# Layer-0 sliding attention: banded row scores, scores computed turned, and the small branch scaled on GpSimd

## The edit

The sliding branch is computed for all 16 heads at once in one PSUM tile of four banks, `wide_ps`. First come row scores of the band only: a block of 32 queries against 64 keys, 64 small products per sequence, each on 8 rows and 32 columns of the array. One reduction over 128x1024 gives the negated row maxima, written into the free ninth row of each query slot (the padded keys hold 1.0 there). The queries are turned a second time, with the maxima in them, and scores are computed again, turned, so that two exponentials of 128x1024 leave the probabilities ready for the value product; the turning and the copies of the probabilities are gone. kT is no longer block-diagonal and is copied once, by ScalarE. The scaling of the small branch's probabilities moves from VectorE to GpSimd. The orders of all four engines change: `normalise` and `small_out` stay one sequence behind, `norm_x` goes two behind, and `compressed` moves to the head of the body.

```diff
-        qT = sb("qT", [P, GROUPS, P])
-        kT = sb("kT", [P, GROUPS, GROUP, P])
+        qT, q2T = sb("qT", [P, GROUPS, P]), sb("q2T", [P, GROUPS, P])
+        kT = sb("kT", [P, GROUPS, WINDOW + P])
-        nmax = sb("nmax", [P, GROUPS, GROUP])
-        probs = sb("probs", [P, GROUPS, GROUP, P])
-        pT = sb("pT", [P, 2, GROUP, P])
+        probs = sb("probs", [P, GROUP, GROUPS, P])
         oTp = sb("oTp", [P, GROUPS, P])
...
-                     "smallT_ps smallT_ready gate_in gate_exp own_var own_qkv own_norm own_res own_ck own_choose own_bd own_in "
+                     "smallT_ps smallT_ready small_factor gate_in gate_exp own_var own_qkv own_norm own_res own_ck own_choose own_bd own_in "
                      "own_out own_gate")
-        scored, maxed, exped = sp_.unit_sems("scored"), sp_.unit_sems("maxed"), sp_.unit_sems("exped")
...
+            def small_scaled(b):
+                pool.wait_ge(s.small_factor, b + 1)
+                for n, part in enumerate((slice(0, COMP), slice(COMP, SMALL))):
+                    last = pool.tensor_tensor(small[:, :, part], small[:, :, part],
+                                              spread(small_den[:, n], 2, part.stop - part.start), ALU.mult)
+                last.then_inc(s.small_ready, 1)
...
+                if not first:
+                    small_scaled(b - 1)
                 block_diagonal(b)
                 if not first:
...
+            def score(b):
                 pe.wait_ge(s.qT_ready, b + 1)
                 pe.wait_ge(s.kT_ready, b + 1)
+                pe.wait_ge(s.oT_out, b)
+                for n in range(GROUP):
+                    pe.matmul(wide_ps[:, n, 0:GROUPS * 2 * WINDOW].rearrange("p (g k) -> p g k", g=GROUPS), G.ident_bf[:],
+                              spread(G.band_mask[:, 0:2 * WINDOW], 1, GROUPS), start=True, stop=False, skip_group_check=True)
+                for g in range(GROUPS):
+                    for turn in range(GROUP):
+                        for n in range(GROUP):
+                            i = (n + turn) % GROUP
+                            mm = pe.matmul(wide_ps[lane(i), n, g * 2 * WINDOW:(g + 1) * 2 * WINDOW], qT[lane(n, HD), g, lane(i)],
+                                           kT[lane(n, HD), g, i * WINDOW:(i + 2) * WINDOW], start=False, stop=True, skip_group_check=True)
+                mm.then_inc(s.scored, 1)
+            def turn_shifted(b):
+                pe.wait_ge(s.maxed, b + 1)
+                for g in range(GROUPS):
+                    mm = pe.transpose(in_ps[:, g * P:(g + 1) * P], chunk(qk_pad[:, 0], g), G.ident[:])
+                mm.then_inc(s.q2_ps, 1)
+            def score_turned(b):
+                for n in range(GROUP):
+                    pe.matmul(wide_ps[:, n, :], G.window_mask[:], spread(G.ident_bf[:], 1, GROUPS), start=True, stop=False,
+                              skip_group_check=True)
+                pe.wait_ge(s.q2_ready, b + 1)
+                for g in range(GROUPS):
+                    for n in range(GROUP):
+                        mm = pe.matmul(wide_ps[:, n, g * P:(g + 1) * P], kT[lane(n), g, WINDOW:], q2T[lane(n), g, :],
+                                       start=False, stop=True, skip_group_check=True)
+                mm.then_inc(s.scoredT, 1)
+            def mix(b):
                 pe.wait_ge(s.v_ready, b + 1)
+                pe.wait_ge(s.exped, 2 * (b + 1))
+                for g in range(GROUPS):
+                    for n in range(GROUP):
+                        mm = pe.matmul(wide_ps[lane(n), 0, g * P:(g + 1) * P], v_aug[:, g * GROUP + n, :], probs[:, n, g, :],
+                                       start=True, stop=True, skip_group_check=True)
+                mm.then_inc(s.mixed, 1)
...
                 for g in range(GROUPS):
-                    mm = pe.matmul(small_ps[:, g * P:(g + 1) * P], qT[:, g, :], ks_bd[:, g, :, :].rearrange("p j k -> p (j k)"),
+                    mm = pe.matmul(small_ps[:, g * P:(g + 1) * P], q2T[:, g, :], ks_bd[:, g, :, :].rearrange("p j k -> p (j k)"),
                                    start=False, stop=True, skip_group_check=True)
...
             def body(b, first, last):
-                score(b, 0)
+                score(b)
                 importance(b)
                 if not first:
-                    pv(b - 1, 2)
-                    turn_p(b - 1, 3)
+                    turn_back(b - 1)
+                turn_shifted(b)
+                score_turned(b)
                 if not last:
                     turn_x(b + 1)
-                score(b, 1)
-                if not first:
-                    pv(b - 1, 3)
                 pick(b)
                 if not last:
                     project(b + 1)
-                turn_p(b, 0)
-                score(b, 2)
-                if not first:
-                    turn_back(b - 1)
-                pv(b, 0)
-                turn_p(b, 1)
                 if not first:
                     turn_small(b - 1)
-                score(b, 3)
-                score_small(b)
+                mix(b)
+                if not first:
+                    turn_o(b - 1)
                 if not last:
                     turn_q(b + 1)
-                if not first:
-                    turn_o(b - 1)
-                pv(b, 1)
-                if not last:
                     turn_k(b + 1)
+                score_small(b)
                 if not first:
                     out_project(b - 1)
-                turn_p(b, 2)
                 if not last:
                     compress(b + 1)
...
+            def kT_out(b):
                 act.wait_ge(s.kT_ps, b + 1)
-                for j in range(GROUP):
-                    rows = slice(j * SLOT, (j + 1) * SLOT)
-                    last = act.copy(kT[rows, GROUPS // 2:, j, :], pick_ps[rows, 0:2 * P].rearrange("p (g t) -> p g t", t=P))
-                last.then_inc(s.kT_ready, 1)
+                act.copy(kT[:, :, WINDOW:], pick_ps[:].rearrange("p (g t) -> p g t", t=P)).then_inc(s.kT_ready, 1)
+            def q2_out(b):
+                act.wait_ge(s.q2_ps, b + 1)
+                act.copy(q2T[:].rearrange("p g t -> p (g t)"), in_ps[:]).then_inc(s.q2_ready, 1)
...
+            def exps(b, half):
+                act.wait_ge(s.scoredT, b + 1)
+                banks = slice(half * GROUP // 2, (half + 1) * GROUP // 2)
+                act.activation(probs[:, banks].rearrange("p n g t -> p n (g t)"), wide_ps[:, banks], ACT.Exp).then_inc(s.exped, 1)
             def oT_out(b):
-                act.wait_ge(s.pv_done, GROUP * (b + 1))
-                act.copy(oTp[:], oT_ps[:]).then_inc(s.oT_out, 1)
+                act.wait_ge(s.mixed, b + 1)
+                act.copy(oTp[:].rearrange("p g t -> p (g t)"), wide_ps[:, 0, :]).then_inc(s.oT_out, 1)
...
             def body(b, first, last):
+                q2_out(b)
                 exps(b, 0)
-                if not first:
-                    pT_out(b - 1, 3)
                 if not last:
                     xT_out(b + 1)
+                exps(b, 1)
                 if not first:
-                    oT_out(b - 1)
-                    small_exp(b - 1)
-                exps(b, 1)
-                exps(b, 2)
+                    smallT_out(b - 1)
+                oT_out(b)
                 if not last:
                     new_values(b + 1)
                     gate_exp(b + 1)
                 if not first:
-                    smallT_out(b - 1)
+                    o_out(b - 1)
                 if not last:
                     qT_out(b + 1)
-                exps(b, 3)
-                if not first:
-                    o_out(b - 1)
-                if not last:
-                    k_half(b + 1)
+                    kT_out(b + 1)
+                small_exp(b)
...
+            def row_max(b):
+                dve.wait_ge(s.scored, b + 1)
+                shift = qk_pad[:, 0, :, HD].rearrange("p (g n) -> p n g", n=GROUP)
+                dve.tensor_reduce(shift, wide_ps[:, :, 0:GROUPS * 2 * WINDOW].rearrange("p n (g k) -> p n g k", g=GROUPS), AX.X, ALU.max,
+                                  negate=True).then_inc(s.maxed, 1)
...
-                own(last)
-                for n, part in enumerate(parts):
-                    last = dve.tensor_tensor(small[:, :, part], small[:, :, part],
-                                             spread(small_den[:, n], 2, part.stop - part.start), ALU.mult)
-                last.then_inc(s.small_ready, 1)
+                last.then_inc(s.small_factor, 1)
...
+            def body(b, age, last):
+                compressed(b)
+                row_max(b)
                 choose(b)
-                if not first:
-                    small_in(b - 1)
-                row_max(b, 1)
+                if age:
+                    normalise(b - 1)
+                if age == 2:
+                    norm_x(b - 2)
+                if age:
+                    small_out(b - 1)
                 picked_out(b)
-                pT_out(b, 0)
-                if not first:
```

(148 more changed lines are left out.)

## What the kernel has to compute

```python
q = _rope(x @ Wq, HD); k = _rope(x @ Wk, HD); v = x @ Wv
# compressed branch: a_comp over 8 blocks, out_comp
# selected branch: the TOPK=2 best blocks, 8 positions of each, out_sel
sw = jnp.einsum('bhsd,bhtd->bhst', q4, k4) * SCALE
wmask = (cols <= rows) & (cols > rows - WIN)          # WIN = 32
a_win = _masked_softmax(sw, wmask[None, None])
out_win = jnp.einsum('bhst,bhtd->bhsd', a_win, v4).transpose(0, 2, 1, 3).reshape(b, s, DOUT)
g = jax.nn.softmax(x @ Wg + bg, axis=-1)
out = g[..., 0:1] * out_comp + g[..., 1:2] * out_sel + g[..., 2:3] * out_win
```

## Where the time went without the edit

| | before |
|---|---|
| median of 3 runs | 2451.22 us |
| profiled execution, its own time | 2451.47 us |
| span of its profile | 2449.7 us |
| busy over the span: PE, DVE, ACT, POOL | 85%, 63%, 40%, 23% |
| stretch 43.80 to 676.80 us (the stage's 32 sequences) | 633.00 us |
| busy in that stretch: PE, DVE, ACT, POOL | 497.95, 518.89, 294.64, 118.59 us |
| granted TensorE clock in that stretch | 0.99 of full speed |

### Profiler output for the unedited kernel

One profiled execution on the slowest core, in us unless ns is written; L12 is line 12 of the kernel. 1 busy time (PEld: TensorE's weight loads), 2 busy tenths in 40 slices (PEclk: granted clock), 3 DMA queues, 4 the chain that ended last, 5 costly groups with the idle time before them and its releaser, 6 DMA issues. The chain is left out here.

```text
span 2449.7 us, 65475 instructions
## 1 busy us (share of the span) xinstructions
PE 2073.8 (85%) x25517; PEld 1488.0 (61%) x25518; DVE 1540.6 (63%) x4382; ACT 977.1 (40%) x2122; POOL 570.6 (23%) x1125
## 2 busy tenths in 40 slices
PE   2877887777789999986859999999888884999967
PEld 1555554555478888874646777777677773545435
DVE  1888888888746666672375666666545553666626
ACT  1444444444434444431103444434244551444422
POOL 1112121112111222221140111111122224555512
PEclk9999999999999999997889999999899995999989
DMA  6000000000010000002240000000000000000000
GB/s 232 1 0 0 0 0 0 0 0 0 1 44 2 7 7 5 5 6 59 76 124 1 0 0 0 0 0 0 1 1 0 0 1 1 1 0 0 0 1 34
DMA packets 30681, 37.41 MB, mean 15 GB/s; under 512 B 9195, under 2 KB 22164, under 8 KB 30088
## 3 DMA queue, kind: packets, MB, share of 16 engines
q1 hardware_dynamic: 28552, 32.28, 3.9%
q0 software_dynamic: 2048, 4.00, 0.6%
HBM read 27.03 MB, written 9.44 MB: 15 GB/s over the span
## 5 line engine op out<-in xcount | busy, mean ns | idle before, releaser
L500 ACT ACTIVATE a_probs<-a_scores,a_nmax 128x128 f32<-128x128 f32 x512 | 146.1, 370 | 226.4 <-DVE a_nmax L597 224.1
L1088 DVE RECIPROCAL x_rden<-x_den 128x256 f32<-128x256 f32 x64 | 112.2, 1753 | 62.9 <-ACT x_den L1035 60.6
L1729 DVE RECIPROCAL t_rden<-t_den 128x256 f32<-128x256 f32 x64 | 112.0, 1749 | 54.0 <-ACT t_den L1691 54.0
L336 PE MATMUL a_scores<-a_kT,a_qT 128*128 128x512 f32 x256 | 131.8, 596 | 0.0
L1530 POOL TENSOR_TENSOR t_rstd<-t_mv,g_consts 128x1 f32<-128x1 f32 x32 | 33.5, 1048 | 399.5 <-DVE t_mv L1744 399.5
L2197 DVE TENSOR_REDUCE f_q_pad<-f_rows_ps 128x16 f32<-128x2048 f32 x32 | 73.4, 2293 | 75.9 <-PE f_rows_ps L1979 75.9
L1900 POOL TENSOR_TENSOR f_gain<-f_gain,g_consts 128x20 f32<-128x20 f32 x32 | 114.1, 3567 | 2.5
L2103 ACT ACTIVATE f_probs<-f_cols_ps 128x1024 f32<-128x1024 f32 x64 | 62.0, 1021 | 82.4 <-PE f_cols_ps L1997 82.4
L597 DVE TENSOR_REDUCE a_nmax<-a_scores 128x4 f32<-128x512 f32 x128 | 87.5, 684 | 3.1 <-PE a_scores L336 1.5
L2103 ACT ACTIVATE x_probs<-x_cols_ps 77x1024 f32<-77x1024 f32 x64 | 61.8, 1014 | 53.4 <-PE x_cols_ps L2002 53.4
L592 DVE COPY a_kT<-a_in_ps 32x256 f32<-32x256 f32 x128 | 53.8, 420 | 44.6 <-PE a_pick_ps L325 43.3
(11 more groups left out here) (431 smaller groups left out, 5677.6 us busy)
## 6 DMA issues: line engine op xcount, KB each, us to landing
g_m_w<-in_m_w SPq DMA_DIRECT2D x2, 2048.0 KB, 18.0
expert_slots<-x_zero SPq DMA_DIRECT2D x8, 320.0 KB
m_tok<-expert_slots SPq DMA_DIRECT2D x8, 320.0 KB, 3.1
expert_results<-m_res SPq DMA_DIRECT2D x8, 320.0 KB, 2.4
g_x<-in_x SPq DMA_DIRECT2D x4, 512.0 KB, 5.6
m_fc_mix<-in_f_fc_mix SPq DMA_DIRECT2D x8, 256.0 KB
m_pj_mix<-in_f_pj_mix SPq DMA_DIRECT2D x8, 256.0 KB
m_pj_s<-in_f_pj_s SPq DMA_DIRECT2D x8, 256.0 KB
```

Of the source, the lines that this page charges most:

```text
L336: pe.matmul(scores[g % 2][:], qT[:, g, :], kT[:, g], start=False, stop=True, skip_group_check=True).then_inc(scored[g], 1)
L500: last = act.activation(probs[:, g, j, :], scores[g % 2][:, j, :], ACT.Exp, bias=nmax[:, g, j:j + 1])
L1088: dve.reciprocal(rden[:, PAIR * u:PAIR * (u + 1), :], den[:, PAIR * u:PAIR * (u + 1), :]).then_inc(inverted[u], 1)
L1729: dve.reciprocal(rden[:, PAIR * h:PAIR * (h + 1), :], den[:, PAIR * h:PAIR * (h + 1), :]).then_inc(inverted[h], 1)
```

## On the chip

The edit saved 4.2% of the run time.

| | before | after |
|---|---|---|
| median | 2450.4 us (4 runs) | 2349.6 us (4 runs, 2342.7 to 2352.3) |
| ratio, 95% interval | 1 | 0.9578, 0.9545 to 0.9611 |
| profiled execution, its span | 2451.47, 2449.7 us | 2342.72, 2341.0 us |
| stage 1, per sequence | 19.1 us | 15.9 us |
| VectorE busy in stage 1, per sequence | 16.2 us | 11.4 us |

Of all runs reported here one was slow (2378.0 us, of the kernel with its products in another order); the ratios leave it out.

The account below looks back on a forecast made before the run. It took a serial sliding chain (10.7 us) plus TensorE's work behind it (7.1 us) to bound stage 1: period 17.8 us against 19.1, 1.3 x 32 = 42 us less, 2409 us, range 2365 to 2462 us.

Parts of the forecast that it names:

- the price of the banded products: First stage, TensorE: 64 banded products are 128 instructions paced by issue at roughly 0.03 us each, 3.8 us per sequence.
- one serial chain: First stage: the whole sliding branch runs serially through a single PSUM tile, 10.7 us with handoffs, formerly pipelined over two banks.
- VectorE no longer binding: First stage: VectorE loses 2.7 us of row maxima, the probability copies and partial kT copies, so stops binding.
- masks and banded products: Start of the sliding chain in the first stage: 3.8 us of products with 0.4 us of masks.
- maxima, second turning, turned scores, exponentials: Rest of the sliding chain: maximum 1.2 us, second turning and copy about 1.3, turned scores 1.2, exponentials 1.94, besides handoffs.
- from there to the next masks: TensorE's work behind the sliding chain, turn_small through compress before the next scores: about 7.1 us by present durations.
- handoffs: Between the sliding chain's steps in the first stage: included without a separate price in its 10.7 us.
- The slower side: Banded products in the first stage not overlapping: 0.06 us per instruction, 3.8 us more per sequence, 2531 us; slower chance 0.14.

## Looking back

### Why the prediction was wrong in size

**Direction and place: right.** The forecast was that only the first attention stage changes and that its time per sequence, 19.1 us, falls to 17.8 us, for 2409 us in all. The stages behind it took 1772.9 us before and 1773.0 after; the stage went to 15.9 us per sequence, and the kernel to 2349.6 us (ratio 0.9578, 0.9545 to 0.9611).

**The main cause of the gain** is that scores computed turned need no turning and no copies of the probabilities, in new orders of work. VectorE's work per sequence fell from 16.2 to 11.4 us: the probability copies and partial key copies are gone, and four row maxima (2.7 us) became one of 1.21 us. TensorE's fell from 15.6 to 14.2 us. Before, VectorE waited for another engine only some 38 of the 400 us from 100 to 500 us, as these two rows have it (total us, times, longest us):

```profile
DVE a_kT L592 <- PE a_pick_ps L325: 28.4, 21, 1.4
DVE a_pT L601 <- PE a_pT_ps L342: 9.8, 20, 0.5
```

That it set the pace there fits this, but was not tested. With the band undone alone, so that the products and maxima run over all 128 keys, the kernel took 2387.6 us: about two thirds of the gain (63 of 101 us by the medians, 69 of 103 by the ratios) comes from computing the scores turned together with the new orders, and the rest, 34 us by the ratios, from the band, whose row maxima take 1.21 us instead of 2.27. How the two thirds divide between the turned scores and the new orders was not tried.

**The step that failed: the price of the banded products.** The prediction said that instructions on 8 rows of the array are paced by issue at 0.03 us each, since 32 of them took 1.17 us and 1.13 us with fewer moving columns (77 instead of 128), and so gave 128 of them 3.8 us (1.17/32 is 0.037 us, which would even make 4.7 us). They took 1.47 us, 0.0115 us each. The two rows compared share the width of the loaded tile, 128 columns; the new products load 32 and move 64. The kernel before had nearer rows, in a later stage:

```profile
1346.23 1.06 PE L1605 MATMUL t_wide_ps<-t_w_a,t_v_a 128*32 128x128 f32 x32
...
1347.46 0.63 PE L1616 MATMUL t_wide_ps<-t_w_b,t_v_b 64*32 64x64 f32 x32
```

With 32 columns loaded and 128 moving an instruction took 0.033 us, hardly less than with 128 loaded; with 32 loaded and 64 moving, on 64 rows, 0.020 us, at which 128 of them would be 2.5 us. So there is no one pace of issue, and a narrow loaded tile alone is not fast either; how loaded columns, moving columns and rows share in the low price stays open, as no run varied one of them alone. The order of the products over rows and columns of the array does not matter (2350.3 us, the burst 1.48 us, with four in a row on the same rows). The median weight load took 187 ns for 8x128 and 102 ns for 8x32. The Trainium skill says in "TensorE: Matmul & The Clock Gate", in the section on LDWEIGHTS, that a weight load takes its time from its columns and not from its rows; the trace agrees in direction, 187 against 102 ns, and 187 ns again for 32x128.

**The assumption behind it that failed: one serial chain, with VectorE no longer binding.** VectorE is still on the loop, from small_in to the row maxima, and the products lie beside it. With the products issued twice TensorE's burst grew by 1.24 us and the period not at all (15.91 against 15.93 us; 2353.6 us). With 0.6 us of extra maxima on VectorE the stretch from small_in to the row maxima grew from 3.91 to 4.44 us; the whole kernel took 2383.7 us, 1.1 us more per sequence, of which the other half goes with a lower clock. The terms of a sequence at full clock:

| term | predicted | measured |
|---|---|---|
| masks and banded products | 4.2 us | 2.0 us |
| wait for VectorE before the row maxima | 0 | 1.3 us |
| maxima, second turning, turned scores, exponentials | 6.5 us | 6.1 us |
| from there to the next masks | 7.1 us | 6.1 us |
| sum | 17.8 us | 15.5 us |

Masks and products cost 2.2 us less than predicted, and of that VectorE gives back 1.3 us: it is busy with small_in, residual and compressed when the products end. Had the products taken 3.8 us, 1.3 us of it would still have been hidden (an estimate from these rows). The rest was 1.4 us too high: 0.4 in the middle, where 5.6 us of priced steps and 0.9 us of handoffs for which no row was named took 6.1 us together, and 1.0 in the tail, 6.1 us instead of 7.1: its steps overlap at their ends, their durations adding up to 6.5 us where their starts span 5.4, and TensorE waits 0.7 us for GpSimd's scaling in front of them.

**What was not foreseen: the clock.** Before, its mean in the stage was 0.99. After, it falls from 2.4 to 1.2 GHz behind the banded products in two of three sequences, and those take 16.0 or 16.25 us instead of 15.53. This cost about 12 us of the gain (0.4 us in each of 31 periods, an estimate from these rows), an error of the other sign. The profile's idle time does not tell when it happens: with the products issued twice TensorE was busy 2.99 of 3.20 us before the fall, and the clock fell. With six bf16 mask products over the whole array behind them, whose result nobody reads, in a version with the small branch's scaling on VectorE, it stayed at 1.00. The same page of the Trainium skill says in its Part 1 that a gate passes half of the clock pulses unless the engine has been active; the two levels agree with the trace, and the busy share of the profile did not tell which it would be.

**The slower side** named in the prediction, products at 0.06 us that do not overlap (2531 us), was off by a factor of five in that price.

**The move of the scaling to GpSimd** was given no price of its own. Undone alone it made the kernel 23 us slower by the ratios (2380.9 us), through the clock: with the six mask products added it took 2327.0 us, 15.15 us per sequence, which is 0.38 us less than the changed kernel's best sequences.

### What to carry to other kernels

Price a small product from a row whose loaded tile and moving tile both have its size; one that shares only the number of array rows was wrong by a factor of 2.6. Before adding a cheaper or dearer burst to a sum, look which engine's work ends last where its result is used: here VectorE hid 1.3 us of it. When a stage ends up with narrow products and short waits on TensorE, read the granted clock per sequence before judging any small edit, since here putting the scaling back on VectorE, which saves 0.4 us per sequence at full clock, lost 23 us over the kernel by the clock, and six whole-array products put into a wait were worth more than the edit.

### What the hardware showed that was not expected

- 128 instructions (64 products) on 8x32 tiles, moving 64 fp32 columns, in 1.47 us (0.0115 us each), in either order over the array that was tried, against 0.037 us for 8x128 tiles moving 128 (32 in 1.17 us), 0.033 for 128x32 moving 128 and 0.020 for 64x32 moving 64.
- The clock at half behind a burst of such small products even where TensorE had hardly been idle; six bf16 products of 128x512 on the whole array behind it (1.47 us), and it stayed full in every sequence from 100 to 500 us.
- The 8x8 `diag` step on VectorE took 0.52 us after and 0.22 us before. In the sequence at 208.64 us it ended at 209.16, and the GpSimd copy of the values beside it ran from 208.69 to 209.15. From the third sequence on it took 0.40 to 0.52 us, each time with a GpSimd instruction beside it; in the first two, and in the kernel before, none ran beside it and it took 0.22 us. That the two get in each other's way is read from this and was not tested by a run; it would be 0.3 us per sequence on the loop.
